# Fewer waits and an earlier addition in the sort-and-sum loop of a two-layer graph kernel

**Profiler page.** The page is one execution under the profiler, slowest core; times in us unless marked ns, Lnnn a source line. Parts: engine busy times, 40 slices in busy tenths (PEclk is TensorE's granted clock), DMA queues, the critical chain, the costliest instruction groups (busy, mean ns, idle before and its releaser), DMA issues.

```text
span 5266.6 us, 88026 instructions
## 1 busy us (share of the span) xinstructions
PE 4284.3 (81%) x20011; PEld 2938.4 (56%) x20011; DVE 4664.2 (89%) x14851; ACT 2903.4 (55%) x7574; POOL 3214.2 (61%) x3370
## 2 busy tenths in 40 slices
PE   8997667676666676655989999999989999898997
PEld 4444333343333343443667777777777777776665
DVE  6888999999999999664579999999999999997666
ACT  3775555555555555300457777777777777673221
POOL 2004777777777777777267777777777777770000
PEclk9998999999999999877999999999999999999999
DMA  6333333333333333436667777777777777773000
GB/s 202 127 127 103 105 105 104 104 104 105 105 105 105 104 105 104 131 105 107 200 198 215 215 215 215 215 215 214 215 215 215 215 215 215 214 215 92 7 17 25
DMA packets 346034, 779.06 MB, mean 148 GB/s; under 512 B 75122, under 2 KB 176519, under 8 KB 345525
## 3 DMA queue, kind: packets, MB, share of 16 engines
q0 software_dynamic: 214608, 659.52, 43.5%
q1 hardware_dynamic: 127285, 111.00, 6.9%
q10 hardware_dynamic: 3632, 2.88, 0.2%
HBM read 691.52 MB, written 81.59 MB: 147 GB/s over the span
## 4 chain that ended last, share of the span: by engine, by line
PE 43%; DVE 28%; issue 11%; POOL 10%; DMA 5%; DVEq 2%; ACT 1%; SPq 0%; ACTq 0%; POOLq 0%
PE pb L1704 12%; PE pb L1688 9%; POOL big L746 5%; DVE walk_s L1058 5%; DVE node_a L1128 5%; POOL big L1668 5%; DVE big L1012 4%; PE pb L421 4%; PE pb L921 3%; PE pb L2112 3%; DMA big<-xt_table,big 3%; DVE walk_s L1057 3%; DVE big L1017 2%; PE pb L2101 2%; DMA big<-kv_table,walk_s 2%
## 5 line engine op out<-in xcount | busy, mean ns | idle before, releaser
L1668 POOL DMA_INDIRECT big<-kv_table,walk_s x1664 | 1584.7, 952 | 529.5 <-issue 474.6
L746 POOL DMA_INDIRECT big<-xt_table,big x1617 | 1553.6, 961 | 554.9 <-issue 451.8
L755 ACT ACTIVATE walk_s<-walk_s,big 128x128 f16<-128x128 f16 x3136 | 1079.6, 393 | 826.3 <-DVE walk_s L1058 822.2
L921 PE MATMUL pb<-big,walk_s 128*128 128x256 f32 x3234 | 1067.8, 426 | 240.0 <-DMA big<-xt_table,big 230.8
L1704 PE MATMUL pb<-big,early 128*128 128x264 f32 x3328 | 837.8, 395 | 102.2 <-issue 85.9
L1128 DVE TENSOR_TENSOR node_a<-node_a,pb 128x256 f32 (+1 forms) x1617 | 661.4, 410 | 195.4 <-PE pb L921 184.5
L832 PE MATMUL pb<-walk_s 128*128 128x256 f16 x1568 | 453.8, 291 | 457.6 <-ACT walk_s L755 398.2
L1688 PE MATMUL pb<-node_a,hot_t 128*128 x3328 | 817.6, 389 | 6.2 <-DVE big L1825 5.8
L921 PEld LDWEIGHTS pb<-big,walk_s 128*128 128x128 f32 x3234 | 566.2, 212 | 325.6 <-DMA big<-xt_table,big 292.5
L1704 PEld LDWEIGHTS pb<-big,early 128*128 128x128 f32 x3328 | 598.7, 190 | 222.9 <-issue 122.5
L832 PEld LDWEIGHTS pb<-walk_s 128*128 128x128 f16 x1568 | 156.7, 100 | 927.6 <-ACT walk_s L755 879.2
(11 more groups left out here) (303 smaller groups left out, 5828.8 us busy)
## 6 DMA issues: line engine op xcount, KB each, us to landing
xt_table<-big SPq DMA_DIRECT2D x98, 512.0 KB, 3.0
big<-kv_table,walk_s POOLq DMA_INDIRECT x1664, 3.7
big<-xt_table,big POOLq DMA_INDIRECT x1617
pens<-pen_table SPq DMA_DIRECT2D x832, 12.1 KB
kv_table<-big SPq DMA_DIRECT2D x49, 256.0 KB, 2.7
x_store<-big SPq DMA_DIRECT2D x49, 128.0 KB, 2.9
big<-in_x POOLq DMA_DIRECT2D x48, 128.0 KB, 3.4
big<-x_store SPq DMA_DIRECT2D x6, 1024.0 KB, 11.9
```

The lines of the kernel that those rows point to most:

```text
L746: e.indirect_dma_start(sum_rows[:, q % SUM_ROWS, k, :], None, xt_table, bass.IndirectOffsetOnAxis(ap=idx_all[:, i:i + 1], axis=0))\
L755: ins = e.activation(hot_v[:, t % SORT_HOTS, v, :], hot_q[:, t % SORT_HOTS, :], ACT.Copy, scale=part_c[:, t:t + 1])
L921: e.matmul(pb[:, bank, 0:D], one_hot, sum_rows[:, q % SUM_ROWS, k, :], start=True, stop=True)\
L1668: e.indirect_dma_start(rows[:, q % ROW_RING, k, 0:2 * D], None, kv_table, bass.IndirectOffsetOnAxis(ap=src_i[:, i:i + 1], axis=0))\
```

**Old kernel.**

| what | value |
|---|---|
| median of 3 runs | 5260.36 us (5258.56 to 5260.82) |
| the profiled execution's own time | 5268.38 us |
| its span | 5266.6 us |
| DVE busy | 4664.2 us (89%) |
| PE busy | 4284.3 us (81%) |
| POOL busy | 3214.2 us (61%) |
| ACT busy | 2903.4 us (55%) |

**Reference program.**

```python
def _L0_gnn_ref(x, edge_index, edge_type, weight, bias):
    row, col = (edge_index[0], edge_index[1])            # (src, dst)
    xt = jnp.einsum('ni,rio->rno', x, weight)            # 8 relations
    messages = xt[edge_type, col]
    out = jax.ops.segment_sum(messages, row, num_segments=num_nodes)
    return jax.nn.relu(out + bias)
...
x = _layernorm(x + _L0_gnn_ref(x, edge_index, edge_type_8, L0_gnn_weight, L0_gnn_bias), axis=-1)
x = _layernorm(x + _L1_gnn_ref(x, edge_weight1, src, dst, ...), axis=-1)
return x
```

**Modification.** Waits that the author holds to be covered by another one are left out. The gather waits for a new block of indices only where one opens. ACT's `weigh` no longer waits for the tile's ring slot, and PE's `sort` no longer waits for the one-hots beside the weighing. PE's wait for gathered rows moves from `total` into `sort`, between its two matmuls, and `total` no longer waits for a free bank. DVE's `sum_hot` no longer waits for a summed item, the wait for the previous addition moves from `add` to `sum_hot`, and `add(i - 3)` stands in front of the sort's one-hots of its iteration.

```diff
+        def opens(i):
+            return i < T and (i == 0 or block_of(i) != block_of(i - 1))
...
@@ l0_gather
-                if i < T:
+                if opens(i):
                     got.done(e, block_of(i))
-                else:
+                elif i == T:
                     e.wait_ge(s_close, LISTED)
@@ l0_scalar, weigh
                 built.done(e, t)
-                moved.free(e, t, SORT_HOTS)
@@ l0_tensor
+            def rows_in(e, i):
+                if i >= 0 and i % 4 == 0:
+                    e.wait_ge(s_rows[i // 4 % SUM_ROWS], ring_count(i))
...
             def sort(t):
...
                 weighed.done(e, t)
-                built.done(e, t)
...
                 e.matmul(pb[:, 0, 0:2 * P], hot_c[:, t % SORT_HOTS, 0:P], vals, start=(u == 0), stop=last,
                          skip_group_check=True)
+                rows_in(e, t - PRE)
                 ins = e.matmul(pb[0:COLS - P, 1, 0:2 * P], ...
@@ l0_tensor, total
-                if k == 0:
-                    e.wait_ge(s_rows[q % SUM_ROWS], ring_count(i))
+                if PRE + i >= T:
+                    rows_in(e, i)
                 if j is None:
                     hot.done(e, i)
-                    added.free(e, i, SUM_BANKS)
@@ l0_vector, add
                 summed.done(e, i)
                 if j is None:
-                    added.free(e, i, 1)
@@ l0_vector, loop
+                if opens(i):
+                    got.done(e, block_of(i))
+                if LAG <= i < T + LAG:
+                    added.free(e, i - LAG, 1)
                 if j is None or j >= READY:
-                    if j is None:
-                        got.done(e, block_of(i))
-                    summed.free(e, i, SUM_HOTS)
                     e.tensor_scalar(sum_hot[:, i % SUM_HOTS, :], ...
-                slot(PRE + i)
-                if i == 0:
+                if i == LAG:
                     e.wait_ge(s_acc0, W)
                 if i >= LAG:
                     add(i - LAG)
+                slot(PRE + i)
```

**Predicted.** The prediction took GpSimd's gathers, about 1.26 us an item, to bound the L0 loop. Some 6 us of POOL's waits and 2 us of earlier start gave 5260.4 - 8, about 5252 us, range 5233 to 5268 us.

**After the run.** The edit hardly moved the run time (+0.41%).

| | before | changed |
|---|---|---|
| median | 5260.77 us (8 runs, 5255.49 to 5261.52) | 5280.61 us (8 runs, 5277.89 to 5285.77) |
| ratio | | 1.0041, 95% interval 1.003 to 1.0052 |
| the profiled execution's own time | 5268.38 us | 5291.21 us |
| its span | 5266.6 us | 5289.5 us |

The changed kernel is slower by 0.41%, about 20 us. The instruction counts show how many waits went: 88026 instructions before, 79919 after, 8107 fewer. Each engine has the same number of busy instructions as before. The profiled executions are not the typical ones: that of the kernel before took 7.6 us more than its median, and that of the changed kernel 10.6 us more than its own. So what follows from the two pages is good to some microseconds.

What follows compares the result with a forecast made beforehand.

Steps and rivals of the forecast that it cites:

- Slower by over 0.2%: Whole kernel: the case of a time more than 0.2% longer than before, chance 0.10.
- GpSimd's gathers set the pace: L0 loop: each gather holds POOL 961 ns plus a 0.31 us gap, about 1.26 us an item; VectorE close behind, 1.23.
- The gap before a gather does not shrink with its wait: L0 loop: the 0.31 us gap before each gather, mostly "issue", should stay although the gather loses one wait an item.
- The 0.29 us that the prediction has for the second layer: Second layer's gather, L1668: a wait only at every fourth gather, yet 474.6 us of "issue" over 1664 gathers.
- The pace of 1.26 us an item stays: L0 loop: 1.26 us an item and nearly all of the stage stay; VectorE, TensorE and ScalarE savings lie beside the critical path.
- as long as POOL keeps its pace: L0 loop: condition under which savings of VectorE, TensorE and ScalarE stay off the critical path.
- these 9 ns: First layer's gathers last 961 ns against 952 in the second, 15 us over 1617, listed under what can be gained.
- The earlier addition saves some 6 us of POOL's waits: POOL's waits for the sum's matmuls: fewer VectorE waits and an earlier addition save a third to half of 17 us.
- The gathers start 2 us sooner: Start of the gathers, which stood 43.0 us for the table's stores: some 2 us earlier through shorter ScalarE and TensorE waits.
- The way to a slower kernel, an addition that finds its matmul unfinished: VectorE in the L0 loop: 0.05 us more in each of 1617 items, about 35 us, for 5295 us; held unlikely.

**Why the prediction was wrong.**

Predicted were 5252 us, in a range of 5233 to 5268; measured were 5280.61 us, slower by 0.41%. "Slower by over 0.2%" had been given a chance of 0.10.

The main cause is the new order of VectorE's instructions, with the addition in front of the sort's one-hots. With this addition alone moved and every wait kept, the kernel took 5288.38 us beside 5259.62. With the old order kept and 5069 of the 8107 instructions left out that the change drops, the waits for additions kept where they were, it took 5254.90 beside 5257.34, a ratio of 0.9999.

The order acts through GpSimd, which sets the pace of this loop, with one gather after another and an even gap between. The mean gather went from 961 to 973 ns, 19.6 us over 1617 gathers, and the idle time before them rose by 3.1 us: 22.7 of the 22.9 us between the two profiled spans. It was 973 ns as well with the addition alone moved. These lengths come from one profiled execution of each kernel. The medians put less weight on them: with the ranking's piece moved, so that the mean gather was back at 961 ns while the addition still stood early, the time fell from 5280.61 only to 5272.11 us, 8.5 of the 20. So the order is shown as the cause, and the longer gathers as the larger part of it in the profile; how the 20 us of the medians divide is not settled.

Point by point:

- **GpSimd's gathers set the pace.** Right. Between 500 and 2180 us of the changed kernel GpSimd was busy for 1278.6 us, in its even gaps for 380.9 and waiting for the sum's matmuls for 20.8, 1680 in all. Busy plus idle time of the gathers also accounts for the difference of the two spans. It did not hold with the old order and all waits as changed: there VectorE set the pace, at 5402.28 us.
- **The gap before a gather does not shrink with its wait.** Right: 451.8 us over 1478 gaps before, 466.8 over 1529 after, 0.31 us both times. (The 0.29 us that the prediction has for the second layer divides by all 1664 gathers; over the 1556 gaps of this kind it is 0.31 there too.)
- **The pace of 1.26 us an item stays, and what VectorE saves lies beside the path "as long as POOL keeps its pace".** This condition failed: from 1000 to 1500 us an item took 1.285 us for 1.266. The prediction saw that a gather lasts 961 ns here and 952 in the second layer, and put these 9 ns among the things to be gained at best. It did not ask what makes them, and so not whether a new order could make more of them. They are best read as VectorE and GpSimd holding each other up: when the sort is over the gathers are at 952 ns in both kernels, and VectorE's busy time rose with theirs, from 4664.2 to 4690.9 us. The step that failed is to take the length of the pacing instruction as fixed while the engine that delays it is being reordered.
- **The earlier addition saves some 6 us of POOL's waits.** Wrong in sign. By the prediction's own reckoning, the waits for the sum's matmuls beyond 0.31 us a gap, they went from some 17 to some 21 us. With the addition moved to the very front of its iteration, which keeps every instruction's neighbours, the gathers kept their 960 ns but the kernel took 5272.04 us beside 5257.34, and the idle time before the gathers was up by 12.6 us in its profile. The waits that were left out brought nothing measurable.
- **The gathers start 2 us sooner.** Not seen: the wait for the table's stores is 43.0 us in both kernels, and the first gather began at 468.0 us for 468.6.
- **The way to a slower kernel, an addition that finds its matmul unfinished.** Not what happened here: between 500 and 2180 us the addition waited 32.5 us for its matmul, for 45.1 in the kernel before. With the addition at the very front it waited 53.5 us, and the loss was 14.7 us, not 35.

How the order lengthens a gather: in the old one the addition stands between copy_predicated, the masked copy that ends a piece of the ranking, and the sum's one-hot. In the new one they touch. Of the gathers that had the one-hot behind copy_predicated as VectorE's latest start 0.55 us in, 147 of 148 lasted 1.00 us or more (1.074 us in the mean, the others 0.966); with the addition in that place, in the kernel before, 42 of 97 did (1.005 us). About 13 of the 20 us of longer gathers between 500 and 2180 us stand at this pair. With the ranking's piece moved so that the addition follows copy_predicated again, and everything else as changed, the mean gather was back at 961 ns and the time at 5272.11 us beside 5259.62. With the sort's first one-hot behind copy_predicated instead of the sum's, 42 of the 43 gathers that met the pair were long, and the kernel took 5277.85 us. The pair is not all of it, though: between 500 and 2180 us of the changed kernel 255 of 1308 gathers were that long, for 139 of 1325 before, and 90 of the 255 met the addition behind the sum's one-hot or the sort's one-hot behind the addition.

The page "SBUF — State Buffer" of the Trainium skill, section "Who interferes with whom", says that VectorE and GpSimd share a pair of ports as an exclusive lock, taken by VectorE instructions of the kind of `tensor_scalar` in a two-port mode, and in part by those with two SBUF inputs, and that whoever starts second waits. The trace agrees as to who is delayed. Its addition aside, VectorE gets held up as well: in the changed kernel between 500 and 2180 us the one-hots took up to 0.54 us, with medians of 0.25 to 0.28, and 275 of the 284 first one-hots of the sort that took 0.30 us or more ended within 0.08 us of the end of a gather. The addition, which reads one input from PSUM, the memory that the matmuls write, stayed at 0.40 to 0.42 us in all 1308 cases. No run here shows the ports themselves, nor why the pair with copy_predicated is worse than a one-hot behind another one-hot, at which hardly any gather was long (2 of 173 in the changed kernel, 0.55 us in).

What stays open: the gathers that did not meet the pair are 6 to 7 ns longer too (0.966 against 0.959 us), some 7 us over 1160 gathers, and no run took them apart. Nor is it known why 12.5 us stay when the mean gather is back at 961 ns. And why the addition at the very front makes GpSimd wait was only placed, in the idle time before the gathers and the 11 us more in front of the addition, not traced further.

**What to carry to other kernels.**

When GpSimd issues the gathers that set the pace, the order of VectorE's instructions is part of that pace: read the mean length of the gather in the page against a stretch or a loop where VectorE does other work, and where it is longer, look in the timeline at which neighbours it meets. A wait that another one covers costs next to nothing on engines that have room, so taking it out is no reason to expect time back; moving a wait does matter, because directly behind the instruction that it waits for, on the same engine, it stalls that engine each time. Change the order and the waits in separate steps, so that each can be judged, and look first for a wait that fits only one of the orders: the moved wait in the old order cost 142.7 us here. Where two effects of a few microseconds are to be told apart, go by the medians and not by one profile of each kernel.

**What the runs showed of the hardware that was not expected.**

- An indirect gather of 128 rows has a steady gap of 0.30 to 0.31 us before it, with and without a wait in front of it (451.8 us over 1478 gaps, 466.8 over 1529).
- VectorE waiting for its own addition, directly in front, starts 0.45 us after that addition's start instead of 0.33: 0.12 us an item, and the kernel that does so in every item took 142.7 us more (5402.28 against 5259.62 us). Leaving out 5069 other waits changed nothing measurable (ratio 0.9999, 0.9989 to 1.0009).
- The length of a gather goes with what stands directly behind copy_predicated 0.55 us after its start: in the mean 0.124 us beyond the usual 0.95 with a one-hot that writes f32 (148 gathers), 0.214 us with one that writes f16 (43), 0.055 us with an addition that reads PSUM (97).
